# Expert results added to x in DRAM by the scatter, and a last stage that only copies

## What was changed

The second experts' results no longer have a DRAM row of their own. The mLSTM stage also stores x to a new DRAM tensor `sums1`. VectorE scales a result by tanh(g)/2 while it adds the bias, which is scaled ahead. The indirect DMA adds the tile's rows to the token's row in `sums1`; two tiles can hold the same token, so each scatter waits until the one before it has landed. The last stage copies `sums1` to the output with four DMAs from DRAM to DRAM. Rows of a tile that hold no token go to spare rows behind the 4096 of the tokens.

```diff
-    y_d = [dram(f"results{l}", ((NT + TOPK * B) * P, P)) for l in range(2)]
+    y_d = [dram("results0", ((NT + TOPK * B) * P, P)), dram("sums1", ((B + NT) * P, P))]
...
# route(1)
+                        ch(ts(bout[1][:], bout[1][:], wt[:, 0, 0:1], None, ALU.mult))
...
-                    ch(ts(srcf[:], row, float(M), None, ALU.mult))
-                    ch(tt(srcf[:], srcf[:], code, ALU.add))
-                    ch(v.scalar_tensor_tensor(unused[:], code, 0.0, cf[:, CF_U:CF_U + NT], ALU.is_equal, ALU.mult))
-                    ch(v.scalar_tensor_tensor(dst[:], srcf[:], float(NT * P - 1), unused[:], ALU.add, ALU.add))
+                    if l == 0:
...
+                    else:
+
+                        ch(ts(srcf[:], cf[:, CF_U:CF_U + NT], float((B + NT) * P - 1), None, ALU.add))
+                        ch(v.scalar_tensor_tensor(unused[:], code, 0.0, srcf[:], ALU.is_equal, ALU.mult))
+                        ch(tt(dst[:], unused[:], src[:], ALU.add))
...
# experts, GpSimd
                     def scatter(i, k, h):
                         g.wait_ge(s_y, i + 1)
-                        g.indirect_dma_start(y_d[l], bass.IndirectOffsetOnAxis(dst[:, i:i + 1], axis=0), y[:, k, :], None).then_inc(s_o[k], 16)
+                        to = bass.IndirectOffsetOnAxis(dst[:, i:i + 1], axis=0)
+                        if l == 0:
+                            g.indirect_dma_start(y_d[0], to, y[:, k, :], None).then_inc(s_o[k], 16)
+                        else:
+                            wait(g, s_o[1 - k], 16 * ((i + 1) // 2))
+                            g.indirect_dma_start(y_d[1], to, y[:, k, :], None, compute_op=ALU.add).then_inc(s_o[k], 16)
...
# experts, VectorE
-                        v.tensor_tensor(y[:, k, :], pmm[L][k][:, 0:P], bb[L][:, k, :], ALU.add).then_inc(s_y, 1)
+                        if l == 0:
+                            v.tensor_tensor(y[:, k, :], pmm[L][k][:, 0:P], bb[L][:, k, :], ALU.add).then_inc(s_y, 1)
+                        else:
+                            v.scalar_tensor_tensor(y[:, k, :], pmm[L][k][:, 0:P], wt[:, 0, 0:1], bb[L][:, k, :], ALU.mult, ALU.add).then_inc(s_y, 1)
...
# mLSTM stage, SyncE
-                skewed(B, [(-4, sp_xn(sp, o, 1)), (0, weights)])
+                def sums(i, k, h):
+                    sp.dma_start(y_d[1][i * P:(i + 1) * P, :], xs[:, i, :]).then_inc(s_sum, 16)
+                skewed(B, [(-4, sp_xn(sp, o, 1)), (-4, sums), (0, weights)])
+                sp.wait_ge(s_sum, 16 * B)
...
# last stage
-                for c in range(PARTS):
-                    for b in range(c * per, (c + 1) * per, per // 2):
-                        sp.dma_start(yg[:, b:b + per // 2].rearrange("p b n d -> p (b n d)"),
-                                     y_d[1][NT * P:, :].rearrange("(p m) d -> p (m d)", m=M)[:, b * TOPK * P:(b + per // 2) * TOPK * P]).then_inc(s_g[c], 16)
-                for c in range(PARTS):
-                    sp.wait_ge(s_x, c + 1)
-                    sp.dma_start(out_d[c * per:(c + 1) * per].rearrange("b s d -> s b d"), xo[:, c * per:(c + 1) * per, :]).then_inc(s_o, 16)
-                sp.wait_ge(s_o, 16 * PARTS)
-
-            @block.vector
-            def _(v):
-                for c in range(PARTS):
-                    bs = slice(c * per, (c + 1) * per)
-                    v.wait_ge(s_g[c], 32)
-                    v.tensor_tensor(yg[:, bs, 0, :], yg[:, bs, 0, :], yg[:, bs, 1, :], ALU.add).then_inc(s_st, 1)
-                    v.wait_ge(s_st, c + 1)
-                    v.scalar_tensor_tensor(xo[:, bs, :], yg[:, bs, 0, :], wt[:, 0, 0:1], xs[:, bs, :], ALU.mult, ALU.add).then_inc(s_x, 1)
+                for c in range(2):
+                    rows = slice(2 * c * quarter, (2 * c + 1) * quarter)
+                    sp.dma_start(flat[rows, :], y_d[1][rows, :]).then_inc(s_o, 16)
+                sp.wait_ge(s_o, 16 * 4)
+
+            @block.scalar
+            def _(act):
+                for c in range(2):
+                    rows = slice((2 * c + 1) * quarter, (2 * c + 2) * quarter)
+                    act.dma_start(flat[rows, :], y_d[1][rows, :]).then_inc(s_o, 16)
```

More of the change, by code:

```diff
@@ L704, in _ @@
                     ch(tt(src[:], src[:], hold[:], ALU.bitwise_or))
-                    ch(ts(srcf[:], row, float(M), None, ALU.mult))
-                    ch(tt(srcf[:], srcf[:], code, ALU.add))
-                    ch(v.scalar_tensor_tensor(unused[:], code, 0.0, cf[:, CF_U:CF_U + NT], ALU.is_equal, ALU.mult))
-                    ch(v.scalar_tensor_tensor(dst[:], srcf[:], float(NT * P - 1), unused[:], ALU.add, ALU.add))
+                    if l == 0:
+                        ch(ts(srcf[:], row, float(M), None, ALU.mult))
+                        ch(tt(srcf[:], srcf[:], code, ALU.add))
+                        ch(v.scalar_tensor_tensor(unused[:], code, 0.0, cf[:, CF_U:CF_U + NT], ALU.is_equal, ALU.mult))
+                        ch(v.scalar_tensor_tensor(dst[:], srcf[:], float(NT * P - 1), unused[:], ALU.add, ALU.add))
+                    else:
+                        ch(ts(srcf[:], cf[:, CF_U:CF_U + NT], float((B + NT) * P - 1), None, ALU.add))
+                        ch(v.scalar_tensor_tensor(unused[:], code, 0.0, srcf[:], ALU.is_equal, ALU.mult))
+                        ch(tt(dst[:], unused[:], src[:], ALU.add))
                     ch.end()
@@ L1022, in build @@
         s_w11 = sem(st, "weights_in_c")
+        s_sum = sem(st, "sums_begun_c")
         o = router_buffers(st, 1)
@@ L1192, in build @@
     with ExitStack() as st:
[L1193 to L1198, removed]
         s_o = sem(st, "out_stored")
+        flat = out_d.rearrange("b s d -> (b s) d")
+        quarter = B * P // 4
         with nc.Block() as block:
```

## The computation

```python
scores = jnp.einsum('bnd,ed->bne', x, expert_tokens)
_, topk_idx = jax.lax.top_k(scores, TOP_K)          # TOP_K = 2
for i in range(num_expert):
    w = jnp.mean((topk_idx == i).astype(x.dtype), axis=-1, keepdims=True)
    y = _expert_mlp(x, W1[i], b1[i], W2[i], b2[i], W3[i], b3[i])
    outputs = outputs + y * w
...
x = x + jnp.tanh(g_ffn[1]) * _L1_ffn_ref(_layernorm(x, axis=-1), ...)
```

## Where the time went without the edit

| | |
|---|---|
| median of 3 runs | 1212.25 us (1210.15 to 1212.66) |
| profiled execution | 1210.33 us, its span 1208.4 us |
| PE busy | 1004.3 us (83%) |
| DVE busy | 789.9 us (65%) |
| ACT busy | 537.3 us (44%) |
| POOL busy | 574.5 us (48%) |
| DMA | 60.35 MB, mean 50 GB/s |
| mean granted clock of TensorE | 0.911 |

### Its profile

The page is one execution under the profiler, slowest core; times in us unless marked ns, Lnnn a source line. Parts: engine busy times, 40 slices in busy tenths (PEclk is TensorE's granted clock), DMA queues, the critical chain, the costliest instruction groups (busy, mean ns, idle before and its releaser), DMA issues. The chain is left out here.

```text
span 1208.4 us, 29615 instructions
## 1 busy us (share of the span) xinstructions
PE 1004.3 (83%) x9865; PEld 814.7 (67%) x9865; DVE 789.9 (65%) x2896; ACT 537.3 (44%) x1509; POOL 574.5 (48%) x810
## 2 busy tenths in 40 slices
PE   2899999993777787758599996589999999999991
PEld 1465555552577776748344443389999999999991
DVE  4799999987465665668477877645555555554543
ACT  1566666662244443423366663134444444444440
POOL 2344444521277777668156664034444444444420
PEclk9899999996599999955599997589999999999996
DMA  6411111000011111122223331000000000000016
GB/s 173 101 35 38 37 37 37 24 13 10 14 51 51 51 49 51 45 73 75 70 65 110 105 92 53 0 23 26 26 26 25 26 26 26 26 25 26 26 20 215
DMA packets 66310, 60.35 MB, mean 50 GB/s; under 512 B 16848, under 2 KB 53936, under 8 KB 66160
## 3 DMA queue, kind: packets, MB, share of 16 engines
q1 hardware_dynamic: 48928, 39.40, 11.0%
q0 software_dynamic: 9088, 18.63, 5.3%
q10 hardware_dynamic: 8144, 0.42, 0.5%
HBM read 42.82 MB, written 15.60 MB: 48 GB/s over the span
## 5 line engine op out<-in xcount | busy, mean ns | idle before, releaser
L770 PE MATMUL pm_f<-in_f,w_f 128*128 128x128 f32 x3408 | 408.4, 277 | 1.0 <-DVE b_f L819 1.0
L792 ACT ACTIVATE in_f<-pm_f,b_f 128x128 f32<-128x128 f32 x852 | 242.8, 368 | 356.1 <-PE pm_f L770 356.1
L770 PEld LDWEIGHTS pm_f<-in_f,w_f 128*128 128x128 f32 x3408 | 395.3, 193 | 1.6 <-issue 1.6
L817 DVE COPY w_f<-wts 128x512 f32 (+1 forms) x355 | 212.9, 602 | 130.7 <-issue 85.1
L746 POOL DMA_INDIRECT results<-y_f,dst x142 | 144.5, 1017 | 227.8 <-DVE y_f L825 209.0
L742 POOL DMA_INDIRECT xg_f<-normed,src x142 | 171.4, 1207 | 124.1 <-SPq L737 72.4
L780 PE MATMUL pm_f<-w_f,in_f 128*128 128x128 f32 x1136 | 151.3, 276 | 0.6 <-ACT in_f L792 0.6
L780 PEld LDWEIGHTS pm_f<-w_f,in_f 128*128 128x128 f32 x1136 | 139.1, 193 | 1.3 <-ACT in_f L792 1.0
L825 DVE TENSOR_TENSOR y_f<-pm_f,b_f 128x128 f32<-128x128 f32 x142 | 40.5, 285 | 125.3 <-PE pm_f L780 124.1
L417 DVE TENSOR_REDUCE mx<-p 128x4 f32<-128x512 f32 x128 | 82.2, 683 | 8.0 <-PE p L512 7.1
L758 PE MATMUL pt_f<-cf,xg_f 128*128 128x128 f32 x142 | 43.2, 304 | 53.1 <-DMA xg_f<-normed,src 52.9
(11 more groups left out here) (235 smaller groups left out, 1758.8 us busy)
## 6 DMA issues: line engine op xcount, KB each, us to landing
wts<-in_L_ffn_W SPq DMA_DIRECT2D x56, 256.0 KB, 3.1
normed<-xn SPq DMA_DIRECT2D x64, 64.0 KB, 1.5
yg_b<-results SPq DMA_DIRECT2D x32, 128.0 KB, 2.0
wts<-results SPq DMA_DIRECT2D x8, 512.0 KB, 6.9
xg_f<-normed,src POOLq DMA_INDIRECT x142, 2.9
results<-y_f,dst POOLq DMA_INDIRECT x142, 2.3
wts<-in_L_ffn_W SPq DMA_DIRECT2D x1, 2048.0 KB, 8.6
out<-wts SPq DMA_DIRECT2D x4, 512.0 KB, 5.3
```

Of the source, the lines that this page charges most:

```text
L770: last = mm(to, wb[n][:, k, c * F + f * P:c * F + (f + 1) * P], act_in[n][:, k, c * P:(c + 1) * P], start=c == 0, stop=c == chunks - 1)
L792: last = nc.scalar.activation(act_in[n + 1][:, k, f * P:(f + 1) * P], pmm[n][k][:, f * P:(f + 1) * P], fn, bias=bb[n][:, k, f:f + 1])
L817: v.tensor_copy(wb[n][:, k, :], frm)
```

## Expected

TensorE was taken to pace the second expert stage and the tail of last scatters, loads and adds to set the program's end. Terms -9 + 3 + 0.7 + 0.3 = -5 us gave 1207 us, range 1200 to 1214.

## Timing with the edit

The edit hardly moved the run time (-0.4%).

The changed kernel takes 1207.24 us (median of 8 runs, 1204.84 to 1207.93), the kernel before 1212.28 us (8 runs, 1210.15 to 1212.89): ratio 0.996, 95% interval 0.9949 to 0.997, so 3.6 to 6.2 us faster, 5.0 us by the medians. The profiled execution took 1206.4 us, its span is 1204.5 us.

What follows compares the result with a forecast made beforehand.

Steps and rivals of the forecast that it cites:

- The last stage gains 9 us, from 19.6 to a likeliest 10.5: Last stage: dropping 4 MB of reads and the adds leaves a 2 MB DRAM-to-DRAM copy, 8 to 15 us; gain 9 us.
- The scatter's wait and landing cost 3 us at the end: End of second expert stage: the last adding scatter starts about 2 us later and lands 1 us later, 3 us in all.
- Inside the stage the wait is hidden: Second expert stage: an adding scatter's landing, put at 3 to 4 us, fits inside a tile of 5.4 us.
- The way to slower: scatters one after another at over 5.4 us: Second expert stage: scatter issue plus landing above 5.4 us would set the pace; at 6 us, about 1250 us; slower 0.16.
- Routing 0.7 us, storing x 0.3 us: Routing chain: scaling the 1024-column bias costs about 0.7 us; storing x costs perhaps 0.3 us at its stage's end.
- The sum of -5 us: Whole kernel: -9 last stage, +3 last scatters, +0.7 bias scaling, +0.3 storing x; chance of faster 0.72.

## Looking back

### Why the prediction was right, and which terms were off

The main cause of the gain is the last stage. It loaded 4 MB, added twice and stored 2 MB through SBUF in 19.55 us; now it copies 2 MB from DRAM to DRAM in 9.21 us. With that stage changed alone (it copies the first results, and the sums are left out) the kernel took 1203.57 us against 1212.05 us, ratio 0.992 (0.9898 to 0.9942), and the stage 9.6 us. The full change took 1207.24 us against 1212.28 us, ratio 0.996 (0.9949 to 0.997), so the rest of it gives back about 3.7 us; the trace shows 4.73 us more at the adding scatter, between the last scatter but one and the copies. The prediction said 1207 us in a range of 1200 to 1214.

- *The last stage gains 9 us, from 19.6 to a likeliest 10.5.* Right in mechanism, 1.3 us too small. The forecast left open whether reading and writing the same bytes in DRAM halves the rate (6 us at 345 GB/s, 12 us if halved). It does not: the 2.10 MB took 6.9 us, 302 GB/s. That is like the 298 and 303 GB/s in the middle of the old last stage, which the forecast's 345 to 420 left out. Two kernels that carried the finished sums through SBUF instead split the gain: with 512 B pieces the stage took 15.6 us, with 4 KB pieces 13.5 us. So 6.1 of the 10.3 us come from halved reading, no adds and stores in 4 KB instead of 512 B pieces, and 4.3 us from copying directly. Their kernels took 1215.1 us (ratio 1.0027, 1.0016 to 1.0039) and 1214.23 us (1.0009, 0.9996 to 1.0022): without the direct copy no gain is left in the time.
- *The scatter's wait and landing cost 3 us at the end.* This step failed in size: the trace shows 2.45 us to the last scatter and 2.28 us from there to the copies, 4.73 us. The later start and landing were foreseen (2 and 1 us, measured 2.45 and about 1.0). What was missed is GpSimd's DRAIN, the instruction at the end of the stage that must be over before the copies begin: it rose from 2.66 to 4.00 us. With the adding taken out and the wait kept, the DRAIN fell back to 2.66 us and the copies followed the last scatter after 5.31 us instead of 7.59, as before the change; the adding is the cause of both. Of the 4.73 us it carries 3.24; the rest is the wait for a plain landing. The time of that kernel, 1205.48 us (ratio 0.9944, 0.9925 to 0.9963), lies 1.8 us under the full change, too little to tell from the spread of the runs.
- *Inside the stage the wait is hidden.* Right. An adding scatter lands 3.2 us after the start of its issue, and the one that did have to wait started 3.95 us after the one before; a tile lasts 5.47 us on TensorE. Only the last two scatters, whose results come 1.5 us apart, met. With a DRAM row for every pair of token and expert, and so no wait, the last one started 1.85 us after the one before. That this saves 2.1 us was not seen in the times (1207.09 us, ratio 0.9958, 0.9943 to 0.9974), only in the trace.
- *The way to slower: scatters one after another at over 5.4 us.* It did not come about, with 1.5 us of room per tile.
- *Routing 0.7 us, storing x 0.3 us.* The scaling of the bias took 0.75 us, one small operation went, and the stretch grew by 0.46 us. The mLSTM stage, which stores x, took 162.14 us against 162.43: the stores cost nothing that shows.
- *The sum of -5 us* met the measured 5.0 us, but because its errors cancel: a gain 1.3 us too small against a cost at the scatter 1.7 us too small, and side costs 0.8 us too large. That it came out so close is luck. The two profiles, cut from the mLSTM stage on, show -5.9 us, with another -0.5 us in the tiles that no step accounts for.

The Trainium skill, "DMA: Bandwidth & Descriptors", section "Rules for kernel authors", says that an accumulating DMA reads its destination and writes it later with nothing holding the bytes in between, and to wait for the earlier one's semaphore. No run here left the wait out on shared rows; what the traces show is the price of the adding, 3.2 us to landing against 2.2. The Trainium skill, "DMA: Bandwidth & Descriptors", section "Specifications", puts the smallest transfer for line rate at 512 B. Here the measurement differs and decides: four stores of 512 KB each ran at 344 to 350 GB/s in pieces of 512 B and at 398 to 445 in pieces of 4 KB.

### What to carry to other kernels

Cost a last stage by the bytes that its queues move, with every hop counted, and by the size of its pieces: here 6.29, 4.19 and 2.10 MB took 19.55, 13.5 and 9.2 us (the 4.19 MB in pieces of 4 KB; in pieces of 512 B they took 15.6). A direct copy leaves out a hop and its bytes. Work moved into a scatter is free while tiles are further apart than its landing, but the end of the loop pays it in full: the last wait, the last landing and the DRAIN of the issuing engine. Before moving arithmetic into DMAs, try the new data path of the last stage alone; here it gained 8.5 us where the full change gained 5.0. That kernel leaves out the sums, so its time tells what the new path is worth and not what a finished kernel takes; nearly all that stands between the two is the adding scatter with its wait.

### What the runs showed of the hardware that was not expected

- The DRAIN of GpSimd at the end of a stage depends on what its DMAs were. It took 2.66 us behind plain gathers and scatters and 4.00 us behind gathers and adding scatters, the same with the wait (4003 ns) and without it (4003 ns). Adding scatters make 144 packets each (576 for four) where plain ones make 32 (128 for four). That the packets are the reason was not tested.
- An adding indirect DMA holds GpSimd for 1.55 to 1.60 us, a plain one 0.97 to 1.00 us.
- A copy from DRAM to DRAM of 2.10 MB took 6.9 us from its first packet to its last, 302 GB/s with each byte read and written; in the three other kernels that end with it, it ran at 286 to 319 GB/s. That is less than the 398 to 445 GB/s of stores in pieces of 4 KB, but those bytes pass a second time.
